# Reordering the first maxima, the copies and the turns of a fused attention and feed-forward kernel

## What was changed

- DVE copies the second half's transposed probabilities of pair `i - 1` between the two maxima of pair `i`, not after both.
- DVE's first maxima no longer stand behind the statistics of x of pairs 2 and 3; those, and GpSimd's reciprocal roots for these pairs, move into step 0. In later steps the statistics of x stand ahead of the residual, and the statistics of x1 follow by one step, not two.
- TensorE turns pair `i - 2` in step `i`, not `i - 3`. GpSimd's second layernorm follows by one step, not two, and its gathers begin a step earlier.
- ScalarE stores the turned pair as the first thing of a step, ahead of the probabilities.
- Between the stages, the bank of each `up_unit` alternates over the first eight units, not six; four units now come ahead of `down_tile(0)`, and two turns, not three, stand there.
- TensorE runs one dummy multiplication less ahead of the first scores, and four after keys and values of pair 2.

```diff
-        UNIT_BANKS = [n % 2 if n < 6 else (2, 0, 1)[n % 3] for n in range(2 * TILES)]
+        UNIT_BANKS = [n % 2 if n < 8 else (2, 0, 1)[(n - 8) % 3] for n in range(2 * TILES)]
...
             def step(i):                                   # gpsimd
                 normalise(i, 0)
+                if i == 0:
+                    rstd_1(2, 3)
                 layernorm_1(i + 2)
                 normalise(i, 1)
-                if has(i - 2):
-                    rstd_2(i - 2, i - 1)
-                    layernorm_2(i - 2)
-                if has(i + 3) and i % 2 == 1:
+                if has(i - 1):
+                    rstd_2(i - 1, i)
+                    layernorm_2(i - 1)
+                if i == 0:
+                    rstd_1(3, 4)
+                elif has(i + 3) and i % 2 == 1:
                     rstd_1(i + 3, i + 5)
-                if 12 <= i < 12 + NT:
-                    gather(0, i - 12)
+                if 11 <= i < 11 + NT:
+                    gather(0, i - 11)
...
-            rstd_1(2, 4)
-            for i in range(PAIRS + 2):
+            for i in range(PAIRS):
                 step(i)
-            for t in range(NT):
-                gather(1, t)
+            gather(1, 0)
+            gather(1, 1)
+            step(PAIRS)
+            gather(1, 2)
+            gather(1, 3)
...
                 attention(i - 1)                           # tensor, end of step(i)
-                turn(i - 3)
+                turn(i - 2)
...
             keys(0).then_inc(s_kq0, 1)
-            warm(2)
+            warm(1)
             scores(0)
...
             keys_values(2)
+            warm(4)
             for i in range(1, PAIRS):
                 step(i)
...
             skip(z)
-            turn(z - 2)
             up_unit(1)
             attention(z)
             up_unit(2)
+            up_unit(3)
             turn(z - 1)
             down_tile(0)
-            up_unit(3)
             up_unit(4)
+            up_unit(5)
             turn(z)
             down_tile(1)
-            up_unit(5)
...
             def step(i):                                   # scalar
+                store_turned(act, copy, i - 3)
                 store_pt(act, copy, i - 1, 0)
-                store_turned(act, copy, i - 4)
                 store_kqv(i + 1)
...
-            store_turned(act, copy, PAIRS - 4)
+            store_turned(act, copy, PAIRS - 3)
...
             def step(i):                                   # vector
                 maximum(i, 0)
+                store_pt(dve, dve.tensor_copy, i - 1, 1)
                 maximum(i, 1)
-                store_pt(dve, dve.tensor_copy, i - 1, 1)
+                if i == 0:
+                    x_stats(2)
                 inverse(i, 0)
-                x1_stats(i - 2)
+                x_stats(i + 3 if i == 0 else i + 4)
                 residual(i - 1)
                 inverse(i, 1)
-                x1_aggregate(i - 2)
-                x_stats(i + 4)
+                x1_stats(i - 1)
+                if i == 0:
+                    x_stats(4)
+                x1_aggregate(i - 1)
...
             x_stats(1)
-            x_stats(2)
-            x_stats(3)
             for i in range(PAIRS):
                 step(i)
...
-            x1_stats(z - 1)
-            x1_aggregate(z - 1)
-            store_turned(dve, dve.tensor_copy, z - 2)
             residual(z)
```

## What the kernel has to compute

```python
# x: (32, 64, 512), ctx: (32, 64, 128), Wq, Wk, Wv, Wskip: (64, 64), up: (16, 32, 128), down: (16, 128, 32)
def xattn(h, ctx):
    q = einsum('oc,bcn->bon', Wq, h)
    k = einsum('oc,bcm->bom', Wk, ctx)
    v = einsum('oc,bcm->bom', Wv, ctx)
    attention = softmax(einsum('bcn,bcm->bnm', q, k) / sqrt(64), axis=-1)
    return einsum('oc,bcn->bon', Wskip, h) + einsum('bnm,bcm->bcn', attention, v)

def ffn(h):                       # 16 heads of 32 channels, after a permutation of the 512 channels
    t = h.reshape(2048, 512)[:, perm].reshape(2048, 16, 32)
    t = gelu(einsum('bhd,hdm->bhm', t, up))
    t = einsum('bhm,hmd->bhd', t, down).reshape(2048, 512)
    return t[:, argsort(perm)].reshape(x.shape)

x = x + tanh(g_xattn[0]) * xattn(layernorm(x), ctx)
x = x + tanh(g_ffn[0]) * ffn(layernorm(x))
```

## Baseline

| what | before |
|---|---|
| median of 3 runs | 155.61 us (155.43 to 155.72) |
| the profiled execution: its time, its span | 155.03 us, 152.7 us |
| PE busy | 134.3 us, 88% |
| ACT busy | 106.8 us, 70% |
| POOL busy | 107.4 us, 70% |
| DVE busy | 87.2 us, 57% |
| PE in the chain that ended last | 63% |
| DVE maxima (L598) and copies of probabilities (L189) in that chain | 6% and 5% |

### Profiler output for the unedited kernel

The page is one execution under the profiler, slowest core; times in us unless marked ns, Lnnn a source line. Parts: engine busy times, 40 slices in busy tenths (PEclk is TensorE's granted clock), DMA queues, the critical chain, the costliest instruction groups (busy, mean ns, idle before and its releaser), DMA issues.

```text
span 152.7 us, 3012 instructions
## 1 busy us (share of the span) xinstructions
PE 134.3 (88%) x948; PEld 76.9 (50%) x948; DVE 87.2 (57%) x189; ACT 106.8 (70%) x339; POOL 107.4 (70%) x176
## 2 busy tenths in 40 slices
PE   6970899899999999999999998989999999999720
PEld 5850756557757757757757755745332222222100
DVE  1625248686688886686786584585753333233310
ACT  3216375778788788788788788778446889888900
POOL 2444536879969969969969999979487317777760
PEclk9999569999999999999999999999999999999985
DMA  4499495002342242242242278989889966896551
GB/s 122 150 242 319 149 344 216 6 0 56 89 137 59 78 137 69 75 137 65 77 137 67 71 189 297 296 242 331 272 271 241 383 240 176 266 355 252 206 206 54
DMA packets 26926, 27.03 MB, mean 177 GB/s; under 512 B 3552, under 2 KB 22176, under 8 KB 26400
## 3 DMA queue, kind: packets, MB, share of 16 engines
q1 hardware_dynamic: 23536, 14.16, 31.3%
q0 software_dynamic: 3008, 12.58, 24.0%
q10 hardware_dynamic: 368, 0.12, 0.3%
HBM read 14.27 MB, written 12.58 MB: 176 GB/s over the span
## 4 chain that ended last, share of the span: by engine, by line
PE 63%; DVE 12%; issue 9%; DMA 6%; POOL 4%; ACTq 2%; ACT 1%; SPq 1%; POOLq 0%
PE wide L447 12%; PE wide L366 11%; PE wide L408 11%; PE wide L421 10%; PE wide L463 10%; PE wide L377 6%; DVE neg_max L598 6%; DVE probs_t L189 5%; DMA x_all<-in_x 3%; DMA wvs_raw<-in_wvs_in 2%; PE wide L400 2%; POOL pn L291 2%; ACT hidden L573 1%; ACTq L45 1%; POOL rstd L255 1%
## 5 line engine op out<-in xcount | busy, mean ns | idle before, releaser
L539 ACT ACTIVATE probs<-wide,neg_max 128x128 f32<-128x128 f32 x128 | 45.0, 377 | 6.8 <-DVE neg_max L598 6.3
L291 POOL TENSOR_TENSOR pn<-probs,inv_sum 128x512 f32<-128x512 f32 x32 | 33.3, 1039 | 15.5 <-DVE inv_sum L604 15.4
L573 ACT ACTIVATE hidden<-wide 128x1024 f32<-128x1024 f32 x32 | 31.1, 1022 | 8.6 <-PE wide L447 7.8
L598 DVE TENSOR_REDUCE neg_max<-wide 128x4 f32<-128x512 f32 x32 | 20.6, 685 | 14.6 <-PE wide L366 14.3
L539 ACT ACTIVATION_READ_ACCUMULATOR probs<-wide,neg_max 128x1 f32 x128 | 27.5, 215 | 0.0
L377 PE MATMUL wide<-ident,pn 128*128 128x128 f32 x128 | 21.2, 290 | 5.0 <-POOL pn L291 5.0
L636 DVE TENSOR_TENSOR ffn_in<-wide,ffn_in 128x512 f32<-128x512 f32 x16 | 11.1, 691 | 21.3 <-PE wide L463 21.3
L447 PE MATMUL wide<-ffn_in,up_sb 32*128 32x512 f32 x128 | 21.2, 638 | 0.0
L408 PE MATMUL wide<-probs_t,kqv 128*64 128x512 f32 x64 | 17.3, 612 | 3.3 <-DVE probs_t L189 3.2
L366 PE MATMUL wide<-kqv,xn 64*128 64x128 f32 x256 | 20.1, 300 | 0.0
L377 PEld LDWEIGHTS wide<-ident,pn 128*128 128x128 f32 x128 | 14.6, 145 | 9.7 <-POOL pn L291 8.0
(11 more groups left out here) (50 smaller groups left out, 167.8 us busy)
## 6 DMA issues: line engine op xcount, KB each, us to landing
scratch<-turned SPq DMA_DIRECT2D x32, 256.0 KB, 2.8
x_all<-in_x SPq DMA_DIRECT2D x2, 1024.0 KB, 9.7
x_all<-in_x SPq DMA_DIRECT2D x4, 256.0 KB, 3.3
x_all<-in_x SPq DMA_DIRECT2D x2, 512.0 KB, 7.4
ctx_all<-in_ctx SPq DMA_DIRECT2D x1, 512.0 KB, 6.9
ctx_all<-in_ctx SPq DMA_DIRECT2D x2, 128.0 KB, 2.8
ctx_all<-in_ctx SPq DMA_DIRECT2D x1, 256.0 KB, 7.1
up_sb<-in_up SPq DMA_DIRECT2D x1, 256.0 KB, 7.4
```

What stands on the lines that cost most here:

```text
L291: pool.tensor_tensor(pn[q % 2][b][:, :, :], probs[q % 2][b][:, :, :], inv_sum[:, q, b, :].unsqueeze(2).to_broadcast([P, NT, M]), ALU.mult) ...
L539: last = act.activation(probs[q % 2][b][:, t, :], score_bank[b][:, t * M:(t + 1) * M], ACT.Exp, bias=neg_max[:, q, b, t:t + 1], accum_out= ...
L573: act.activation(hidden[n % 4][:, :, :], wide_of(n)[:, :, :], ACT.Gelu).then_inc(s_gelu, 1)
L598: dve.tensor_reduce(neg_max[:, q, b, :], score_bank[b].rearrange("n (t m) -> n t m", t=NT), AX.X, ALU.max, negate=True).then_inc(s_max, 1)
```

## Forecast, written ahead of the run

TensorE's order was taken to set the end in three places: start 4.8 us, repeating step 2.5 and passage 1.0 sum to 8.3 us of 155.61, giving 147.3 us, between 145.0 and 151.0.

## On the chip

Change in run time: -4.8%.

The changed kernel takes 148.4 us (median of 4 runs, 147.22 to 149.87) against 155.52 us before (155.24 to 155.72): a ratio of 0.952, with a 95% interval of 0.944 to 0.959. The profiled execution took 147.22 us, the fastest of the four, with a span of 145.4 us, against 155.03 and 152.7 us; so what the traces give (7.30 us of span) stands a little above the 7.1 us of the medians.

The account below looks back on a forecast made before the run.

Parts of the forecast that it names:

- the start: Kernel's beginning, through the second scores: earlier first maxima and a better kept TensorE clock give 4.8 us.
- the earlier maxima: At the kernel's beginning: without statistics waiting for x ahead of them, the first maxima begin some 3.3 us earlier.
- the clock: At the kernel's beginning: shorter gap and four dummy multiplications keep most of TensorE's clock in second scores, transposes and skip, 1.5 us.
- The repeating step: Steps over the pairs: attention no longer waits for VectorE's copy, 0.19 us in each of 13 steps, 2.5 us.
- GpSimd's small slack: Repeating steps: GpSimd has little slack left in every second step, so some of the gain may not come; no size.
- The passage: Between the stages: one turn of 1.0 us leaves TensorE's order, with its wait; partly covered, so counted as 1.0 us.
- The 0.53 us of waiting: Between the stages: TensorE's wait at the turn that leaves, 0.53 us, expected to go with it.
- The strongest way to the other side: Repeating steps: copy delays second maximum and second half's exponentials 0.68 us in 15 steps; about 159 us; slower: chance 0.04.

## Review

### Why the prediction was right, and where its terms were not

The time was forecast at 147.3 us and measured at 148.4; the direction and the size hold. The main cause is the start. In the kernel before, the first maxima stood in VectorE's order behind statistics that waited for x, so TensorE stood idle for 4.27 us and then worked at half clock. With that gone the third scores begin 4.71 us earlier in the traces (19.04, not 23.75), of 7.30 us that the span lost. With the start alone put back the changed kernel took 151.1 us. So in the medians the start is worth 2.7 of 7.1 us, the largest single part and yet less than half.

The start was forecast at 4.8 us: 3.3 for the earlier maxima and 1.5 for the clock. The sum held against the 4.71 of the traces, and so does its split along the path: the first transposes began 3.19 us earlier, and the way from there to the third scores, now at the full clock, became 1.52 us shorter. But part of the 3.3 is luck. The maxima had begun 3.42 us behind the scores and then began 0.04 behind them, as forecast. ScalarE gave 1.08 of this back, which the prediction did not see: its exponentials stand behind its copy of keys and values, and began 1.78 us after the maxima, not 0.70. What made up for it is that the first scores ended 0.89 us earlier, 0.56 of it because they took 1.16 us in this execution and 1.72 in that of before.

How much of the start is the clock differs between executions. In one whose instructions were the same up to there, but whose matmuls ran as long as at half clock until 17.5 us, the third scores began at 21.86 us. So about 2.8 us of the 4.71 hung on the clock. What is left for the order alone is between 0.7 us (against the 22.59 us of the start put back, whose first scores took 2.08 us as well) and 1.9 us (against before). Dummy multiplications alone, in the old order, brought the time from 154.65 to 153.08 us. That the part on the clock isn't had in every execution is a possible reason why the runs of the changed kernel lie 2.65 us apart (147.22 to 149.87); none but the fastest of them has a trace, so this is argued and not shown.

The repeating step was forecast at 0.19 us in each of 13 steps, 2.5 us. The mechanism was right: attention had waited for VectorE's copy, and without that wait TensorE is busy for 49.30 of 49.30 us. With the copy alone put back the changed kernel took 150.05 us, its steps are 5.71 us again, and those from pair 3 to pair 12 take 51.40 us, as before. The step that failed is the count. The nine intervals between the scores of pairs 3 and 12 gained 2.10 us, 0.23 each, and the three last ones gave 1.42 us back, so the term is 0.68 us in all. The prediction named GpSimd's small slack, but took the steps as alike and didn't follow what else the diff puts on GpSimd. The first gather (1.22 us) moved into a step that also holds the roots of two pairs (76.59 to 77.63 in the trace), and one interval grew to 6.91 us. With the gathers a step later that interval was 5.50 us, and these three intervals took 17.13 us, as before the change: the two with a gather ahead of them took 5.81 and 5.82 us, not less than the 5.71 of before. Nothing was gained by gathering earlier: the passage took 46.47 us with the earlier gathers and 46.46 with the later ones.

The passage, from the last scores to the end of the last down tile, was forecast at 1.0 us, for the turn that leaves it, and gave 2.09. The turn, with 1.10 us by difference (48.56 to 47.46 us with the old order of units; no run put the turn back alone), was sized rightly. The 0.53 us of waiting that the prediction set beside it were a wait of the weight load alone, all of it covered by the skip's multiplications. Missing from the sum was a term for the four units ahead of the first down tile: with the old order of units alone the passage took 47.46 us and not 46.47. They give ScalarE GELUs to work on while TensorE turns and multiplies down; it waited 2.06 us at that place with the old order and 1.31 with the new.

The strongest way to the other side, that the later second maximum delays ScalarE by 0.68 us a step, did not come. In a step of the changed kernel the second maximum ended at 60.56 us, while ScalarE was still at the first half's exponentials, the last of which began at 60.45.

### What to carry to other kernels

Where an engine's fixed order puts work that waits for a load ahead of work on the critical path, the cost is the idle time and then the clock that TensorE loses in it; here dummy multiplications in the idle time, with no change of order, won back 1.6 us of the kernel's time. When a step that one engine fills is made shorter, add up every other engine's work step by step, not for a mean step: the one step with two rare items on it decides. And an engine's share in the chain that ended last does not say that it is the limit, where two chains run side by side (GpSimd held 45% of it here, while TensorE was busy for all of the nine steps); busy time over the stretch, or putting one part back, says more.

### What the runs showed of the hardware

TensorE's clock at the start differs from one execution to the next with the same instructions. In three kernels that are the same up to there the first scores took 1.16, 1.71 and 2.08 us, and in the third the matmuls stayed long until about 17.5 us. Of this the recorded clock shows nothing: its column reads 1.00 in the windows view of that third execution,

```profile
8.00:18.00 10.00, 9.07 (x52) 7.70 (x51) 4.29 (x11) 4.32 (x20) 5.99 (x13) 1.00 0.91 257
```

while before the change the second scores took 2.08 us at a granted 0.50 (16 to 18 us), which is the 1.2 GHz level. So in these traces the column shows a clock that falls after it has risen, and not one that has yet to rise; the length of a known matmul shows both. The Trainium skill, "TensorE: Matmul & The Clock Gate", section "What's actually happening", says that the number of first matmuls at the low clock varies between runs of one kernel, and its section "Seeing it yourself" that recorded clock events have been seen to be unreliable; these runs agree, and there the third scores came 2.8 us later.

A pause as short as 1.77 us, after 2.84 us of dummy multiplications, came ahead of a fall of the clock at 16.93 us in the kernel with the dummies alone; after the changed kernel's 1.07 us there was none.
